# Attention's eight tiles written out, and each batch's mask and factors made one batch ahead

**Trace summary.** The page is one execution under the profiler, slowest core; times in us unless marked ns, Lnnn a source line. Parts: engine busy times, 40 slices in busy tenths (PEclk is TensorE's granted clock), DMA queues, the critical chain, the costliest instruction groups (busy, mean ns, idle before and its releaser), DMA issues. The chain is left out here.

```text
span 1643.1 us, 28390 instructions
## 1 busy us (share of the span) xinstructions
PE 1554.7 (95%) x8798; PEld 1298.6 (79%) x8798; DVE 905.0 (55%) x2332; ACT 705.3 (43%) x1786; POOL 487.1 (30%) x869
## 2 busy tenths in 40 slices
PE   7799999898999999978899999899999999979999
PEld 6677777444888888766699999899989999968887
DVE  4211111522666666862677777777777777723334
ACT  3212120101444444433466666566656666622322
POOL 1100000000333334730655554455445545200000
PEclk9899999998999999989899999999999999989999
DMA  4300020002456565456455555455545555464441
GB/s 161 83 26 25 25 81 1 30 32 78 147 180 190 166 194 178 148 161 215 159 186 185 191 183 189 150 194 181 192 146 185 182 192 192 153 218 154 154 154 52
DMA packets 168995, 234.51 MB, mean 143 GB/s; under 512 B 21051, under 2 KB 111323, under 8 KB 167708
## 3 DMA queue, kind: packets, MB, share of 16 engines
q1 hardware_dynamic: 149740, 164.69, 31.4%
q0 software_dynamic: 18432, 67.12, 12.2%
q10 hardware_dynamic: 688, 1.07, 0.2%
HBM read 174.10 MB, written 58.72 MB: 142 GB/s over the span
## 5 line engine op out<-in xcount | busy, mean ns | idle before, releaser
L1353 PE MATMUL pS<-kg,qb 128*128 128x288 f32 (+1 forms) x1024 | 284.8, 401 | 31.2 <-POOL kg L1242 18.6
L1261 ACT ACTIVATE pr<-pr,nmax 128x544 f32<-128x544 f32 x256 | 192.0, 750 | 236.7 <-DVE nmax L1309 231.9
L1376 PEld LDWEIGHTS pO<-pT,vg 128*128 128x128 f32 x2048 | 269.4, 192 | 13.4 <-ACT pT L1270 0.3
L1376 PE MATMUL pO<-pT,vg 128*128 128x128 f32 x2048 | 270.6, 275 | 0.2 <-ACT oo L1278 0.2
L1309 DVE CUSTOM_DVE_ANT_0 pr<-pS,mask,rstd_b 128x544 f32<-128x544 f32 x256 | 200.7, 784 | 80.0 <-PE pS L1353 69.3
L1353 PEld LDWEIGHTS pS<-kg,qb 128*128 128x128 f32 x1024 | 176.4, 192 | 69.0 <-DVE nmax L1309 21.8
L1242 POOL COPY kg<-kc 128x256 f32 x512 | 195.0, 431 | 86.8 <-PE pS L1353 82.2
L1073 PE MATMUL pp<-wTh_q,xh 128*128 (+1 forms) x384 | 160.5, 418 | 11.9 <-DVE qvo L943 7.5
L1362 PE MATMUL pP<-ident,pr 128*128 128x128 f32 x1024 | 160.5, 279 | 0.3 <-DVE pTn L1330 0.3
L1075 PE MATMUL pp<-wTh_q,xl 128*128 (+1 forms) x384 | 152.2, 396 | 0.0
L1074 PE MATMUL pp<-wTl_q,xh 128*128 (+1 forms) x384 | 152.0, 396 | 0.0
(11 more groups left out here) (182 smaller groups left out, 2633.8 us busy)
## 6 DMA issues: line engine op xcount, KB each, us to landing
q_s<-qvo SPq DMA_DIRECT2D x64, 256.0 KB, 2.3
qb<-q_s SPq DMA_DIRECT2D x64, 256.0 KB, 4.2
o_s<-oo SPq DMA_DIRECT2D x32, 512.0 KB, 5.5
o_in<-o_s SPq DMA_DIRECT2D x16, 1024.0 KB, 9.7
vn<-v_s SPq DMA_DIRECT2D x192, 64.0 KB, 2.7
on<-in_L_cond_Wo_dram SPq DMA_DIRECT2D x16, 512.0 KB, 4.8
wo_s<-wo SPq DMA_DIRECT2D x16, 512.0 KB, 3.5
kn<-in_L_cond_k_cache_dram SPq DMA_DIRECT2D x16, 512.0 KB, 4.2
```

Of the source, the lines that this page charges most:

```text
L1261: nc.scalar.activation(pr[:, k % 4, 0:NKEY], pr[:, k % 4, 0:NKEY], ACT.Exp, bias=nmax[:, i:i + 1], scale=-1.0, accum_out=total[:, i:i + 1] ...
L1353: mm = nc.tensor.matmul(pS_keys[:, keys], qb[h // HH][:, h % HH, :], kg[m % 2][:, first_page:end_page, h, :], start=True, stop=True)
L1376: nc.tensor.matmul(out, vg[m % 2][:, c, HD * h:HD * (h + 1)], pT[:, i, P * c:P * (c + 1)], start=(c == 0), stop=False)
```

**Starting point.**

| | before |
|---|---|
| time, median of 3 runs | 1644.84 us (1644.74 to 1647.22) |
| the profiled execution: time, span | 1644.88 us, 1643.1 us |
| TensorE matmul, busy | 1554.7 us (95%) |
| TensorE weight load, busy | 1298.6 us (79%) |
| VectorE, busy | 905.0 us (55%) |
| ScalarE, busy | 705.3 us (43%) |
| GpSimd, busy | 487.1 us (30%) |

**Task.**

```python
L = NPP * PSIZE                                   # 512
k_all = jnp.concatenate([kc, k], axis=1)          # cached keys, then the new ones
v_all = jnp.concatenate([vc, v], axis=1)
valid_c = jnp.arange(L)[None, :] < cache_seqlens[:, None]
valid = jnp.concatenate([valid_c, jnp.ones((bsz, seqlen), dtype=bool)], axis=1)
...
scores = jnp.einsum('bqhd,bkhd->bhqk', q, k_all) * SCALE
scores = jnp.where(valid[:, None, None, :], scores, -1e+30)
probs = jax.nn.softmax(scores, axis=-1)
o = jnp.einsum('bhqk,bkhd->bqhd', probs, v_all)
```

**Patch.** Every engine's tiles are unrolled, so that all numbers of batches and units are constants. The mask has two slots, as the factors already had. Those of batch 0 are made ahead of the first unit; those of each later batch during the batch before it: the factors in its step 4, the mask in its step 6, behind that step's `norm`. The wait of `top` for both stays where it was.

```diff
--- before.py
+++ after.py
@@ -1106,7 +1106,7 @@
         row = sb("row", [P, 2, KC], I32)
         seqf = sb("seqf", [P, B])
         keyf = sb("keyf", [P, L], F16)
-        mask = sb("mask", [P, NKEY])
+        mask = sb("mask", [P, 2, NKEY])
         rstd = sb("rstd_b", [P, 2, HK])
 
         pr = sb("pr", [P, 4, NKEY + VN])
@@ -1142,16 +1142,13 @@
         TOP = 512 - PSIZE * PARTS[0][1]
         V_LOADS = 16 * KC
 
-        first = lambda j: isinstance(j, int) and j == 0
+        first = lambda j: j == 0
 
         def tiles(eng, body):
 
 
-            body(0, 0, True)
-            with eng.Fori(0, NT // 2 - 1) as i:
-                body(2 * i + 1, 1, True)
-                body(2 * i + 2, 0, True)
-            body(NT - 1, 1, False)
+            for j in range(NT):
+                body(j, j % 2, j < NT - 1)
 
         def back(fn, j, k, lag):
 
@@ -1291,23 +1288,32 @@
                 dve.wait_ge(key_ready, 1)
                 nc.vector.tensor_copy(seqf[:, :], seqi[:, :]).then_inc(const, 1)
                 nc.vector.tensor_copy(keyf[:, :], keyi).then_inc(const, 1)
-                nc.vector.memset(mask[:, L:NKEY], 0.0).then_inc(const, 1)
-                dve.wait_ge(const, 3)
+                for i in range(2):
+                    nc.vector.memset(mask[:, i, L:NKEY], 0.0).then_inc(const, 1)
+                dve.wait_ge(const, 4)
+
+                def factors(b, i):
+
+                    nc.vector.tensor_copy(rstd[:, i, :], keep["q_rstd"][:, bass.ds(HK * b, HK)]).then_inc(mask_done, 1)
+
+                def mask_of(b, i):
+
+                    nc.vector.tensor_scalar(mask[:, i, 0:L], keyf[:, :], seqf[:, bass.ds(b, 1)], MASK,
+                                            ALU.is_ge, ALU.mult).then_inc(mask_done, 1)
+
+                factors(0, 0)
+                mask_of(0, 0)
 
                 def top(j, k):
 
                     u, i, m = NU * j + k, k % 2, k // HK
                     if k % HK == 0:
-                        nc.vector.tensor_copy(rstd[:, m % 2, :], keep["q_rstd"][:, bass.ds(HK * (BT * j + m), HK)])\
-                            .then_inc(mask_done, 1)
-                        nc.vector.tensor_scalar(mask[:, 0:L], keyf[:, :], seqf[:, bass.ds(BT * j + m, 1)], MASK,
-                                                ALU.is_ge, ALU.mult).then_inc(mask_done, 1)
                         dve.wait_ge(mask_done, 2 * (BT * j + m + 1))
                     ge(dve, t_done, u - 3)
                     dve.wait_ge(s_done, u + 1)
                     nc.vector.sem_inc(unit_seen, 1)
                     nc.vector.tensor_tensor_reduce(out=pr[:, k % 4, 0:NKEY], in0=pS_keys,
-                                                   in1=mask[:, :], scale=rstd[:, m % 2, k % HK:k % HK + 1], scalar=3e38, op0=ALU.add, op1=ALU.min,
+                                                   in1=mask[:, m % 2, :], scale=rstd[:, m % 2, k % HK:k % HK + 1], scalar=3e38, op0=ALU.add, op1=ALU.min,
                                                    accum_out=nmax[:, i:i + 1]).then_inc(max_done, 1)
 
                 def norm(j, k):
@@ -1335,6 +1341,12 @@
                         back(split_t, j, k, COPY)
                         back(top, j, k, 0)
                         back(norm, j, k, 1)
+                        m = k // HK
+                        if k < NU and (more or m < BT - 1):
+                            if k % HK == 4:
+                                factors(BT * j + m + 1, (m + 1) % 2)
+                            if k % HK == 6:
+                                mask_of(BT * j + m + 1, (m + 1) % 2)
 
                 tiles(dve, body)
```

**Forecast.** The prediction took TensorE to set attention's pace. From 1644.8 us it took 12 us for the batch starts and 8.5 us for the loop's turns, about 1624 us, between 1617 and 1633 us.

**After the run.** Run time went down by 1.7%.

The changed kernel takes 1617.64 us (median, 1616.77 to 1619.46) where the kernel before took 1645.07 us (1644.74 to 1647.22) beside it: 27.4 us less, a ratio of 0.9832 with a 95% interval of 0.9815 to 0.9849.

What follows compares the result with a forecast made beforehand.

Steps and rivals of the forecast that it cites:

- TensorE bounds attention, so only its stops count: Attention: TensorE's matmuls are busy 19.68 of 20 us in an ordinary stretch, so a change pays only where TensorE stands still.
- The batch starts give 11 to 12 us: Attention's batch starts: of 12.4 us that TensorE's scores waited for `top`, in 31 waits, 11 to 12 us are gained.
- The mask is moved and not shortened: Ordinary step: the moved mask overfills VectorE's 0.54 us of waits by about 0.15 us, which slack before TensorE's next scores takes.
- `top` waits for factors and mask to end: Batch start: factors and mask, 0.69 us, stand between scores and `top`, which waits for their end; TensorE waits 0.4 us each.
- The loop's turns give 8 to 9 us: Attention's two loop turns: 54 fewer matmuls, or 7.4 us, and a little more beside them; written out, 8 to 9 us go.
- Written-out code might stop at all seven tile boundaries: Rival: longer code stops all engines for instructions at seven tile boundaries, 7 x 4.2 us = 30 us, about 1654 us; slower 0.03.

**Why the prediction was right in direction and place, and short in size.**

The main cause of the 27.4 us: TensorE sets attention's pace, and it no longer stops. It stopped at the start of each batch of 8 units, where VectorE could not finish a unit's work within the 2.44 us that TensorE needs for one, and at two turns of the loop. With the change a batch takes 19.55 us, which is 8 x 2.44: TensorE's pace with nothing lost. First to last unit, attention went from 651.3 to 624.6 us. Batch starts gave 16.8 us of that (with the tiles written out alone the batches took 20.11 us, with the mask made ahead as well 19.55 us; summed from the second batch to the last but one, 16.2 us, and 0.6 us in the first), and the loop 10.0 us (written out alone, attention took 642.3 us, its first batch 1.0 us longer for a slow step at the start). The rest of the difference lies within the variation of stages that did not change.

Point by point:

- *TensorE bounds attention, so only its stops count.* Right. Its matmuls went from 19.68 to 20.00 us busy in an ordinary 20 us.
- *The batch starts give 11 to 12 us.* Right in the mechanism, too small: 16.8 us. This is the term that was mis-sized. It was read from the idle time before TensorE's matmuls, 12.4 us in 31 waits, as if all of them were batch starts. Two of the 31, 2.1 us, are the fill at attention's start and stand after the change too; that left 10.3 us in 29, so less of the row was batch starts than the prediction took. The weight load ahead of each of those matmuls stood 0.57 us where the matmul was charged 0.33 us, and the weight loads' waits, 21.8 us before and 3.9 us after, give 17.9 us. The Trainium skill, in "Perfetto Trace Analysis" under "Summary: the profiler window per engine type", says that a matmul's reported end is estimated. By that rule a matmul's idle time is counted from a modelled end. That fits the trace, in which its stop is 0.2 us shorter than that of the weight loads, but no run shows that this is the reason.
- *The mask is moved and not shortened; its 0.69 us overfill VectorE's 0.54 us of waits, and slack catches the rest.* The result held, the step did not. In the batch's seventh unit (step 6) the mask takes 0.48 us and fits into the 0.54 us. The 0.69 us were those of a batch start, where GpSimd copies keys at the same time. Slack would not have caught all of it: with the mask put behind `norm` of a batch's first step, beside the copies, it took 0.61 us and each batch lost 0.15 us, 1622.23 us in all.
- *`top` waits for factors and mask to end.* Only 0.21 us of a batch start's 0.56 us was that wait: made one batch ahead but left in front of `top`, the batches still took 19.90 us. The other 0.35 us was VectorE's work, which stood beside GpSimd's copies. The copies' share shows at the last batch's start, which has none beside it: TensorE's weight load stood 0.26 us there, wait included, against 0.57 us. With factors and mask both behind `norm` the batches took 20.03 us when that stood in the first step and 19.55 us when it stood in step 6, away from the copies. So the two slots alone are worth 0.21 us of the 0.56; the rest came from the choice of a step in which VectorE's work fits. The same work in front of `top`, in a step without copies, was not tried.
- *The loop's turns give 8 to 9 us.* Nearly right: the turns were 8.8 us of longer batches, and the 30 batches behind the first were 0.04 us shorter each with the tiles written out, 10.0 us in all. A part of it was the clock: behind the second turn TensorE ran 3.4 us at a granted clock of 0.51.
- *Written-out code might stop at all seven tile boundaries.* It did not: all batches across such a boundary take 19.54 or 19.55 us. Two batches took 19.72 us, with a single step of 2.80 us each, in which VectorE stood 0.64 and 0.47 us before `top`. One of these steps, at unit 150 counted from 0, is as long in all four kernels that place mask or factors elsewhere (it starts there between 1154 and 1164 us), which points to a place in the program; what it waits for was not tried.

The two short sizes, 16.8 for 12 and 10.0 for 8.5 us, are why 1617.64 us lies at the lower end of 1617 to 1633 us and not at 1624 us. That it lies inside at all, by 0.64 us, is owed to the width of the range and not to the sum. What stays open is why the engines stop 3 to 4 us at a turn: the profile shows an idle time without a releaser, and no run here looks behind that.

**What to carry to other kernels.**

When another engine sets the pace, extra work on a helper engine was free as long as each step's whole work on it fitted into the pace (factors and mask both in step 6: a step of 2.44 us, nothing lost), so place it by the helper's idle time in that step, and use durations measured beside what runs there. Read a stop of TensorE from its weight loads as well as its matmuls; the larger one was the right one here (with the tiles written out alone 0.54 against 0.29 us, where 0.56 us of a batch was lost). Look at when each wait of a row took place before giving the whole row to one cause. A loop's turn cost about 4 to 7 us of a pipeline that was full on both sides, so few turns of long bodies are worth writing out, as long as the written-out stretches already run at full pace.

**What the runs showed of the hardware that was not expected.**

GpSimd's copies from SBUF to SBUF make some of VectorE's operations longer: the mask 0.48 to 0.69 us, `norm`'s long operation 0.48 to between 0.62 and 0.69 us, the factors 0.17 to 0.36 us, while `top`, which reads the scores from PSUM, took 0.78 us in all 256 units of every run. The Trainium skill, in "SBUF — State Buffer" under "Who interferes with whom", says that VectorE shares a pair of SBUF ports with GpSimd, that copies and operations with scalars can use it and then block against GpSimd for a whole instruction. The trace agrees for these three, but `norm`'s short operation (128x96), with a scalar too, took 0.31 us beside the copies and without them. The 0.2 us by which each of the three was longer is about half of one of GpSimd's copies (0.40 us, the median), not all of it.

A stop can cost more than itself. In the kernel before, TensorE's weight loads stood 3.25 us at the first turn, and the granted clock behind it was 1.00; they stood 3.66 us at the second, and the clock behind it was 0.51 for 3.4 us. With the mask made ahead and the loop kept they stood 4.06 us at the first turn, and the clock was 0.50 for 5.4 us; at the second 3.94 us, and 0.50 for 3.1 us. The faster code inside the loop paid 12.2 us for its two turns where the slower had paid 8.8 us; why its stops were longer was not tried. Those 3.4 us are most of why each part alone (9.0 and 13.4 us of attention's time) adds up to 4.3 us less than both together (26.7 us).
